# A decoder layer on one core: VectorE does three cross-attention steps ahead of the routing choice

## The edit

In VectorE's turn the call of `choose` is moved down past three others. `choose(p(-5))` makes five small operations on 100x32 elements or fewer: the maximum of the logits (lmax), the difference to it (ld), a key, its maximum (kmax) and the one-hot choice (oh). The three that now come ahead of it are the masked cross scores (sB with its maximum mxB), the first residual (z1) and the scaled cross maxima (nmB).

```diff
                 weighted(b(-5))
                 maxima(b(-3), 0)
-                choose(p(-5))
                 masked_scores(b(-6), M2)
                 first_residual(b(-5), M0)
                 cross_maxima(b(-6))
+                choose(p(-5))
                 maxima(b(-3), 1)
                 stats(1, b(-5))
                 moments(1, b(-5))
```

## What the kernel has to compute

```python
scores = jnp.einsum('bhqd,bhkd->bhqk', qh, k_rec) / math.sqrt(d)
scores = scores * decay[None, None, :, :]
attn = jax.nn.softmax(scores, axis=-1)
...
scores = jnp.einsum('bqk,bmk->bqm', qh, kh) * scale
scores = jnp.where(mask == 0, jnp.float32(-1000000000.0), scores)
attn = jax.nn.softmax(scores, axis=-1)
...
score = jax.nn.softmax(xf @ Wg + bg, axis=-1)
gate = jnp.max(score, axis=-1)
idx = jnp.argmax(score, axis=-1)
onehot = jax.nn.one_hot(idx, n_exp, dtype=jnp.int32)
pos = jnp.sum((jnp.cumsum(onehot, axis=0) - 1) * onehot, axis=-1)
keep = pos < cap
...
x = _layernorm(x + attn(x)); x = _layernorm(x + xattn(x, ctx)); x = _layernorm(x + ffn(x))
```

## Where the time went without the edit

| | us |
|---|---|
| median of 3 runs | 624.84 |
| lowest, highest | 624.66, 629.14 |
| profiled execution, own time | 631.23 |
| its span | 629.4 |
| busy TensorE / VectorE | 567.8 (90%) / 480.9 (76%) |
| busy ScalarE / GpSimd | 376.1 (60%) / 330.8 (53%) |

### Its profile

One profiled execution on the slowest core, in us unless ns is written; L12 is line 12 of the kernel. 1 busy time (PEld: TensorE's weight loads), 2 busy tenths in 40 slices (PEclk: granted clock), 3 DMA queues, 4 the chain that ended last, 5 costly groups with the idle time before them and its releaser, 6 DMA issues. The chain is left out here.

```text
span 629.4 us, 19889 instructions
## 1 busy us (share of the span) xinstructions
PE 567.8 (90%) x5744; PEld 511.7 (81%) x5744; DVE 480.9 (76%) x2105; ACT 376.1 (60%) x993; POOL 330.8 (53%) x562
## 2 busy tenths in 40 slices
PE   4489999999999999999999799827999999999990
PEld 4478888888888878878888587617999999999990
DVE  2268889989999999999999578633877687777771
ACT  0147777777777777777787477624544535545430
POOL 2135455665675766666666456540244545536445
PEclk9679999999999999999999699857999999999995
DMA  7666755756555555565556562113586886877810
GB/s 201 164 197 183 214 147 156 210 137 179 156 139 174 160 154 162 163 170 151 159 166 219 187 211 71 36 39 123 154 263 215 263 263 214 272 222 246 275 34 21
DMA packets 90391, 108.02 MB, mean 172 GB/s; under 512 B 14110, under 2 KB 78419, under 8 KB 90350
## 3 DMA queue, kind: packets, MB, share of 16 engines
q1 hardware_dynamic: 83664, 100.35, 54.1%
q0 software_dynamic: 4096, 5.81, 2.9%
q10 hardware_dynamic: 2590, 1.36, 0.9%
HBM read 81.97 MB, written 26.32 MB: 172 GB/s over the span
## 5 line engine op out<-in xcount | busy, mean ns | idle before, releaser
L1406 POOL TENSOR_TENSOR space<-space,mx 100x400 f32<-100x400 f32 x128 | 108.0, 854 | 93.4 <-DVE mx L1128 92.9
L1128 DVE CUSTOM_DVE_ANT_0 space<-bank,cst 100x100 f32<-100x100 f32 x512 | 102.4, 255 | 12.3 <-PE bank L576 9.6
L804 PE MATMUL bank<-bxT,w 128*128 128x200 f32 x512 | 91.7, 338 | 2.1 <-ACT bxT L837 2.1
L804 PEld LDWEIGHTS bank<-bxT,w 128*128 128x128 f32 x512 | 88.4, 194 | 2.6 <-ACT bxT L837 2.6
L879 ACT ACTIVATE space<-space 100x400 f32<-100x400 f32 x128 | 66.6, 534 | 14.2 <-POOL space L1406 14.1
L826 PE MATMUL bank<-w2h,hh 128*100 128x256 f32 x256 | 72.9, 285 | 0.1
L826 PE MATMUL bank<-w2h,hl 128*100 128x256 f32 x256 | 71.9, 281 | 0.0
L826 PE MATMUL bank<-w2l,hh 128*100 128x256 f32 x256 | 71.8, 280 | 0.0
L588 PE MATMUL bank<-cst,space 100*100 100x100 f32 x512 | 66.9, 254 | 1.0 <-ACT space L879 1.0
L837 ACT ACTIVATE pT<-bank 100x400 f32<-100x400 f32 x128 | 63.5, 497 | 1.3 <-PE bank L602 0.9
L1038 ACT ACTIVATE space<-bank,b 128x200 f32<-128x200 f32 x64 | 23.7, 422 | 57.6 <-PE bank L804 57.6
(11 more groups left out here) (136 smaller groups left out, 1525.9 us busy)
## 6 DMA issues: line engine op xcount, KB each, us to landing
w<-in_w SPq DMA_DIRECT2D x32, 1024.0 KB, 6.0
cT<-in_ctxT SPq DMA_DIRECT2D x32, 361.0 KB, 4.2
keys_d<-khl SPq DMA_DIRECT2D x64, 100.0 KB, 3.1
queries_d<-qhl SPq DMA_DIRECT2D x64, 100.0 KB
kM<-keys_d SPq DMA_DIRECT2D x64, 100.0 KB, 2.4
qS<-queries_d SPq DMA_DIRECT2D x32, 200.0 KB, 3.1
slots<-empty SPq DMA_DIRECT2D x5, 650.0 KB, 4.0
space<-slots SPq DMA_DIRECT2D x16, 203.1 KB
```

The source lines that it names most:

```text
L804: i = mm(psH[q][:, (j % 2) * CAP:(j % 2 + 1) * CAP], w1[:, r, c, j * P:(j + 1) * P], bxT[:, r, c, :], start=c == 0, stop=c == DC - 1)
L1128: i = dve.tensor_tensor_reduce(sc[:, h, :], psS[g % 2][0:S, j * S:(j + 1) * S], dec, 1.0, -3.0e38, ALU.mult, ALU.max, mx[:, h:h + 1])
L1406: pool.tensor_tensor(quad, quad, mx[:, g * HQ:(g + 1) * HQ].rearrange("p (h o) -> p h o", o=1).broadcast_to([S, HQ, S]), ALU.subtract).the ...
```

## Measured

Slower: a run takes 0.51% more time than it did.

| | before | after |
|---|---|---|
| median, us | 626.32 (20 runs) | 629.28 (20 runs) |
| lowest to highest, us | 623.39 to 629.14 | 626.35 to 634.48 |
| ratio, 95% interval | | 1.0051 [1.0032, 1.0071] |
| span of the profiled execution, us | 629.4 | 632.7 |
| busy VectorE, us | 480.9 | 468.5 |

The account below looks back on a forecast made before the run. With VectorE's pass about 1.0 us shorter per pair, TensorE was taken as the limit, its idle time capping the gain at 0.5 us per pair. Counting 0.38 us over about 15 pairs: 624.8 - 5.8 = 619.0 us, range 615.0 to 624.0 us.

Parts of the forecast that it names:

- a gain of 0.38 us in each of 15 pairs: Steady part: of 0.5 us TensorE idle time per pair, 0.38 us counted as gained, 5.8 us in all.
- The wait for the first residual (z) should go: TensorE before the cross output product: its regular wait of up to 0.5 us would vanish, the residual coming about 2.26 us earlier.
- The masked scores would start about 2.26 us earlier: VectorE: moved ahead of choose, they would start after lmax at about 300.34 us instead of at 302.60 us.
- The logit difference (ld) is held up by GpSimd and will take about 0.3 us: VectorE, L1190: GpSimd's subtraction holds ld to 1.34 us; three moved operations would fill that hold-up, leaving about 0.3 us.
- VectorE saves 1.0 us per pair, and TensorE becomes the limit: Full pipeline: VectorE's pass shortens about 1.0 us per pair; TensorE's idle time, 0.5 us per pair, caps the gain.
- the 0.5 us of idle time that the prediction meant to collect: TensorE from 200 to 300 us: 2.24 us idle in 4.4 periods, 0.5 us per pair, taken as the gain's cap.
- About 15 pairs in the steady part: Full pipeline: about 15 pairs would gain, 7.6 us at the cap, counted as 5.8 us.
- The prediction's own way to a slower kernel, both small operations held by the subtraction: Cross maxima, then ld held by GpSimd's subtraction; one-hot result delays places and routing 0.3 us per pair, giving 630 us.

## Review

### Why the prediction was wrong

The prediction was 619.0 us, in a range of 615.0 to 624.0 us, from a gain of 0.38 us in each of 15 pairs. The kernel with the change took 629.28 us, 1.0051 [1.0032, 1.0071] times the one before.

**The main cause.** While the pipeline empties, VectorE has to wait for TensorE's cross scores before it can do the masked scores. The old order did choose, the five small operations of the routing choice, in that time. The new order puts the wait first and choose behind it. With the new order only in turn 18, the last of the 21 turns that has masked scores, and everything else as before, the kernel took 1.0040 [1.0008, 1.0071] times the time of the one before, that is 2.5 us of 625.8 us with an interval from 0.5 to 4.4 us; the two profiled executions differ by 631.8 - 629.4 = 2.4 us. With the new order in the five emptying turns it took 1.0038 [1.0005, 1.0070], and with it in all other turns and not in these 0.9979 [0.9950, 1.0009]. The full change was 1.0051. The last two multiply to 1.0017, and the quotients of the medians, 1.0048 and 1.0012, to 1.0060: the runs show where the loss is made, and its size only to some 0.3%. Besides this loss the hoped-for gain in the full pipeline stayed away, 0.06 us per pair where the sum had 0.38 us.

**How one late operation comes to 2.5 us.** In turn 18 VectorE idles 1.15 us before the masked scores, where it had idled 0.17 us. The masked scores do not start later by it; choose now stands between them and the statistics. Statistics, GpSimd's scale and ScalarE's normalisation follow late, and TensorE's transposes with them: measured from the logit difference of turn 17 in each trace, they start 399.67 - 375.78 = 23.89 us later instead of 398.89 - 375.94 = 22.95 us, 0.94 us more. Another 1.36 us arises between the transposes and TensorE's product for the places of the tokens: 410.22 - 399.67 = 10.55 us instead of 408.08 - 398.89 = 9.19 us. TensorE's idle time before the transposes is 1.58 instead of 0.65 us, and its granted clock in the window from 401 to 404 us is 0.58 instead of 1.00: it has fallen to 1.2 GHz, its lower level, for most of that window. In the kernel before it is still 1.00 from 404 to 405 us and 0.51 from 405 to 406 us. The same cross scores product takes 1.41 instead of 0.82 us. From the logits product (L702, 401.46 us) to the cross output product (L685, 404.00 us) TensorE waits for nothing, and that takes 2.54 us instead of 402.20 - 400.68 = 1.52 us; so 1.02 of the 1.36 us are slower products. The Trainium skill, "TensorE: Matmul & The Clock Gate", section "Part 1: The HAM clock gate (the "warmup" mystery)", says that the clock falls to 1.2 GHz when the engine idles. The trace agrees: the fall comes after the longer idle time. That the clock makes the larger part of the loss is read from these rows; no run held the clock and kept the delay, and the interval of the run with turn 18 alone also has room for the 0.94 us without more.

**The wait for the first residual (z) should go: right.** TensorE waited for it nine times from 100 to 400 us, 4.3 us in all. After the change that wait is not there.

**The masked scores would start about 2.26 us earlier: wrong, and this is the step that failed.** It took VectorE's place in its order for the time at which the work can start, and did not look up the producer. TensorE's cross scores end only 0.25 us before the masked scores begin, in the full pipeline of the changed kernel (300.20 and 300.45 us) and in turn 18 of the kernel before (394.74 and 394.99 us). Counted from aT, an operation shortly ahead of the moved ones that kept its place, the masked scores start 300.45 - 298.47 = 1.98 us later where it was 302.60 - 299.34 = 3.26 us: they came 1.28 us earlier and not 2.26 us. In the full pipeline they wait 0.89 us for TensorE in each turn, and in turn 18 1.16 us. The prediction treated an order without idle time on VectorE as if nothing were being waited for; choose was what filled that time.

**The logit difference (ld) is held up by GpSimd and will take about 0.3 us: right.** It took 0.19 us instead of 1.34 us, and VectorE was busy 12.4 us less over the kernel. Before, ld ended 0.05 us after GpSimd's subtraction in each turn of the full pipeline. With choose one step later still it ran beside another subtraction, from 307.30 to 308.15 us against 307.25 to 308.10 us, with no indirect DMA near it. The Trainium skill, "SBUF — State Buffer", section "SBUF: two separate sides", describes an exclusive lock between VectorE, when it reads two SBUF inputs, and a GpSimd operation that reads SBUF, under which the loser waits for the whole instruction. The trace agrees that ld, with two inputs in SBUF, ends with the subtraction. It differs in who goes first: by the Trainium skill that is the one that starts first, but ld stands in the trace from 300.56 us, the subtraction from 300.99 us, and ld ended last.

**VectorE saves 1.0 us per pair, and TensorE becomes the limit: the saving was right, the use of it wrong.** 1.15 us came off ld and 0.89 us came back as the wait for the cross scores. I read the rest from the rows: the two engines hand work to each other in a ring, from TensorE's cross scores through VectorE's masked scores, residual, cross maxima and now choose to the second maxima (mx), and back to TensorE's last score product. The work in that ring on VectorE's side lasted 0.28 us longer than what TensorE had to do meanwhile, and it waited that long for mx each turn. So the 0.5 us of idle time that the prediction meant to collect became 0.3 us of another wait, and the period of one turn went from 22.73 to 22.67 us: 0.06 us per pair, not 0.38 us. The remaining 0.14 us went into TensorE's own busy time, 155.35 us before and 156.33 us after in seven turns with the same 1919 products; why is open. With choose behind the second maxima too, the period rose to 23.16 us and the kernel took 1.0040 [1.0013, 1.0067] times the time before, since ld was held again and TensorE waited for the one-hot choice.

**About 15 pairs in the steady part: wrong.** aT of turns 7 and 16 starts at 140.15 and 344.77 us before, and at 139.82 and 343.76 us after: nine turns run at the full period, and TensorE's wait for z stands nine times as well. They gained 0.68 us together. Nine times 0.38 us would have been 3.4 us and not 5.8 us.

**The emptying turns were not considered.** The sum counted only pairs of a full pipeline and put the turns that empty it at nothing; they cost what is said above. The prediction's own way to a slower kernel, both small operations held by the subtraction, did not occur: the cross maxima took 0.14 us.

**What stays open.** Two more differences between the profiled executions before and after were not isolated. As the pipeline fills, turn 6 takes 0.99 us longer in the changed kernel, where TensorE waits 0.81 us for ScalarE's copy oT, which stood behind 1.47 us of waiting for a scatter DMA. The other two kernels with the new or a later order in the filling have such a wait not there but in turn 17, of 0.85 and 1.12 us; the three with the old order there have none. And the wait for the context rows is 5.4 us instead of 4.0 us, while in a kernel with the same order up to there it was 3.5 us.

### What to carry to other kernels

Before moving an operation ahead on an engine, look up when its producer on the other engine ends; if that is later than the new place, what it overtook was free filling, and a wait is put ahead of it. Check the fill and the emptying of a software pipeline apart from its steady turns: there the slack lies elsewhere, and one order need not serve both (here it can differ, as these turns are unrolled). An idle time of 0.3 us per turn on the limiting engine is not a gain in hand; ask which wait comes next in the same ring.

### What the runs showed of the hardware

- A VectorE operation with two SBUF inputs, however small, waited until GpSimd's subtraction on 100x400 elements (0.86 us) had ended. ld (32 elements a partition) took 1.34 us in the full pipeline where GpSimd issued an indirect DMA and then subtracted, 0.85 us beside the subtraction alone and 0.19 us beside neither. In the first case it had been issued at 300.56 us, ahead of the subtraction at 300.99 us, and still ended after it. A reduction with one input (lmax, 0.18 us) and the maxima out of PSUM (0.26 us) were not held.
- Not every GpSimd instruction held it. In the changed kernel ld took 0.19 us inside a GpSimd operation on 100x1 elements:

```profile
119.87 0.19 DVE L1190 TENSOR_TENSOR ld<-lg,lmax 100x32 f32<-100x32 f32 x1
```

```profile
119.78 0.58 POOL L1389 TENSOR_TENSOR rs<-ve,half 100x1 f32<-100x1 f32 x1
```

  Beside the issue of an indirect DMA it went both ways: in the kernel before, ld took 0.19 us at 375.94 us, inside an issue from 375.75 to 376.82 us, while the one-hot choice, issued at 119.11 us, took 0.93 us instead of 0.19 us and ended 0.18 us after an issue from 118.79 to 119.86 us. What decides it no run shows.
- TensorE's granted clock after its wait for the context rows, near 350 us, differed with the length of the wait. After 4.0 us (the kernel before) it was 0.50 from 355 to 360 us and 0.59 from 360 to 365 us. After 3.9, 4.0 and 5.4 us in three other traces it was 0.50 from 355 to 360 us as well. After 3.5 us (the new order up to turn 15) it was 1.00 in both:

```profile
350.00:355.00 5.00, 4.58 (x21) 0.66 0.39 117
355.00:360.00 5.00, 5.00 (x98) 1.00 0.50 146
```

  After 3.0 us (choose behind the second maxima) it was 0.66 from 355 to 360 us, around the end of the wait, and 1.00 from 360 to 365 us. The profiled execution with the wait of 3.5 us was shorter by 4.2 us than that of the kernel before, while the ratio of the two kernels over all runs was 0.9979. A single trace can thus differ by more than the effect under study. The clearest comparison here is that of the kernel before with the one changed in turn 18 alone, as these two traces run together up to turn 17.
